# Capped attention: score products from fp32r parts, the softmax division moved behind the output product, and the value copies on ScalarE

### What is the reference?

```python
def _L1_attn_ref(tokens, norm_w, Wq, Wkv, Wo, q_gamma, k_gamma):
    x = _rmsnorm(tokens, norm_w)
    q = x @ Wq
    k, v = jnp.split(x @ Wkv, 2, axis=-1)
    q, k, v = (split(q), split(k), split(v))          # (b, heads, n, 64)
    q = _head_rmsnorm(q, q_gamma)                     # q / |q| * (gamma + 1) * 8
    k = _head_rmsnorm(k, k_gamma)
    sim = jnp.einsum('bhid,bhjd->bhij', q, k)
    sim = jnp.tanh(sim / SOFTCLAMP) * SOFTCLAMP       # SOFTCLAMP = 50
    attn = jax.nn.softmax(sim * DIM_HEAD ** (-0.5), axis=-1)
    out = jnp.einsum('bhij,bhjd->bhid', attn, v)
    out = out.transpose(0, 2, 1, 3).reshape(b, n, HEADS * DIM_HEAD)
    return out @ Wo
```

### What does the change do?

The queries and keys, scaled by their factor, are written as an upper part in fp32r and a lower part, the remainder, in fp32r, by two VectorE instructions that both read PSUM; ScalarE no longer takes part in the first four of these copies. A score product is three fp32r products added up in PSUM: upper by upper, lower keys by upper queries, upper keys by lower queries. The sums over keys are made as one column for each tile of 128 queries and head, with the summed exponentials as weights and a column of ones as moving data, into a small PSUM tile of their own. The undivided heads go straight into the output product, one head on each half of the rows and each into a bank of its own, in the same slot as the key sums; VectorE multiplies each head's product by the reciprocal of the sum (one number for a row) as it adds it to x, in eight instructions. The copies of the values out of PSUM move from VectorE to ScalarE, behind exp of slots 2 and 3 of each half. A half now has 14 uses of the banks in another order.

```diff
-        Q = sb("Q", [P, N])
-        K = sb("K", [P, N])
+        Q_hi = sb("Q_hi", [P, N], F32R)
+        Q_lo = sb("Q_lo", [P, N], F32R)
+        K_hi = sb("K_hi", [P, N], F32R)
+        K_lo = sb("K_lo", [P, N], F32R)
         prob = sb("prob", [P, 2, 2, 2, QW])
         pairs = sb("pairs", [P, 2, 2, QW])
         acc = sb("acc", [P, 2, 2, QW])
-        heads = sb("heads", [P, QW])
-        rec = sb("rec", [P, QW])
-        OT = sb("OT", [P, QW])
+        OT = sb("OT", [P, 2, QW])
+        rec = sb("rec", [P, 2, 8])
         psS = ps("psS", [P, 2, 2, QW])
         psO = ps("psO", [P, QW])
         psP = ps("psP", [P, 2, BANK])
+        psK = ps("psK", [P, 2, 8])
...
-                    pe.wait_ge(pp_out, use(g, i, 0) - 3)
+                    pe.wait_ge(pp_out, use(g, i, 0) - 2)
                 elif i % HALF == 2:
                     pe.wait_ge(pp_out, use(g, i, 0) - 1)
                 for k in range(2):
                     keys = slice(b * S + (2 * kp + k) * P, b * S + (2 * kp + k + 1) * P)
-                    for e in range(2):
-                        h = slice(64 * e, 64 * e + 64)
-                        last = nc.tensor.matmul(psS[:, k, e, :], K[h, keys], Q[h, b * S + qh * QW:b * S + (qh + 1) * QW],
-                                                start=True, stop=True)
+                    queries = slice(b * S + qh * QW, b * S + (qh + 1) * QW)
+                    for x, (keys_part, queries_part) in enumerate(((K_hi, Q_hi), (K_lo, Q_hi), (K_hi, Q_lo))):
+                        for e in range(2):
+                            h = slice(64 * e, 64 * e + 64)
+                            last = nc.tensor.matmul(psS[:, k, e, :], keys_part[h, keys], queries_part[h, queries],
+                                                    start=x == 0, stop=x == 2)
                 last.then_inc(s_ps, 1)
...
-            def key_sums(n, u, g, v):
-
-                bank(n)
+            def key_sums(g, v):
+
                 pe.wait_ge(sum_done, START + (KP - 1) * (g * UNITS + v))
+                pe.wait_ge(rec_done, unit(g, v) - 1)
                 if (g, v) == (0, 0):
                     pe.wait_ge(cleared, START + 2)
                 for e in range(2):
-                    last = nc.tensor.matmul(psP[64 * e:64 * e + 64, u % 2, :], m.ones[:, 0:64], acc[:, (v + 1) % 2, e, :],
-                                            start=True, stop=True)
-                last.then_inc(pp_ps, 1)
+                    for t in range(4):
+                        last = nc.tensor.matmul(psK[:, (v + 1) % 2, 4 * e + t:4 * e + t + 1],
+                                                acc[:, (v + 1) % 2, e, t * P:(t + 1) * P], m.ones[:, 0:1], start=True, stop=True)
+                last.then_inc(k_ps, 1)
 
             def project_out(n, u, g, v):
-                bank(n)
-                pe.wait_ge(ot_ready, unit(g, v) + 1)
+
+                bank(n + 1)
+                pe.wait_ge(heads_done, unit(g, v))
                 if v < 2:
                     pe.wait_ge(wo_in, START + (g + 1 + v) * 16)
                 for t in range(4):
-                    last = nc.tensor.matmul(psP[:, u % 2, t * P:(t + 1) * P], OT[:, t * P:(t + 1) * P], wo[:, :],
-                                            start=True, stop=True)
-                last.then_inc(pp_ps, 1)
+                    for e in range(2):
+                        h = slice(64 * e, 64 * e + 64)
+                        last = nc.tensor.matmul(psP[:, (u + e) % 2, t * P:(t + 1) * P], OT[h, (v + 1) % 2, t * P:(t + 1) * P],
+                                                wo[h, :], start=True, stop=True)
+                last.then_inc(pp_ps, 2)
...
                         queries_keys(use(g, i, 0), 0, b, 0)
                     elif p == 1:
-                        key_sums(use(g, i, 2), 2, g, 2 * half)
+                        key_sums(g, 2 * half)
+                        project_out(use(g, i, 2), 2, g, 2 * half)
                     elif p == 2:
-                        queries_keys(use(g, i, 4), 4, b, 3)
+                        queries_keys(use(g, i, 5), 5, b, 3)
                     elif p == 3:
-                        values_in(use(g, i, 6), 6, b, 1)
+                        values_in(use(g, i, 7), 7, b, 1)
                     elif p == 4:
                         transposes(use(g, i, 8), 8, groups + 1, 0, 1)
                     elif p == 5:
-                        key_sums(use(g, i, 9), 9, g, 2 * half + 1)
+                        key_sums(g, 2 * half + 1)
+                        project_out(use(g, i, 9), 9, g, 2 * half + 1)
                     elif p == 6:
-                        transposes(use(g, i, 11), 11, groups + 2, 1, 1)
+                        transposes(use(g, i, 12), 12, groups + 2, 1, 1)
                     elif p == 7:
-                        transposes(use(g, i, 12), 12, groups + 2, 1, 0)
+                        transposes(use(g, i, 13), 13, groups + 2, 1, 0)
                     values(g, i)
                     if p == 0:
                         queries_keys(use(g, i, 1), 1, b, 1)
                     elif p == 1:
-                        queries_keys(use(g, i, 3), 3, b, 2)
+                        queries_keys(use(g, i, 4), 4, b, 2)
                     elif p == 2:
-                        values_in(use(g, i, 5), 5, b, 0)
-                    elif p == 3:
-                        project_out(use(g, i, 7), 7, g, 2 * half)
+                        values_in(use(g, i, 6), 6, b, 0)
                     elif p == 5:
-                        transposes(use(g, i, 10), 10, groups + 1, 0, 0)
-                    elif p == 7:
-                        project_out(use(g, i, 13), 13, g, 2 * half + 1)
-            key_sums(use(PAIRS, 0, 0), 0, PAIRS, 0)
-            project_out(use(PAIRS, 0, 1), 1, PAIRS, 0)
+                        transposes(use(g, i, 11), 11, groups + 1, 0, 0)
+            key_sums(PAIRS, 0)
+            project_out(use(PAIRS, 0, 0), 0, PAIRS, 0)
...
-            def first_heads(i):
-                for j, x in enumerate((1, 0)):
-                    act.wait_ge(pp_ps, START + 7 + 2 * i + j)
-                    nc.scalar.activation((Q, K)[x][:, i * CH:(i + 1) * CH], psP[:, j, :], ACT.Copy, scale=fac[:, x:x + 1])\
-                        .then_inc(pp_out, 1)
-
-            act.wait_ge(factor_done, START + 2)
-            first_heads(0)
             for g in range(0, PAIRS):
                 for i in range(SLOTS):
-                    if (g, i) == (0, 1):
-                        first_heads(1)
                     act.wait_ge(s_ps, START + g * SLOTS + i + 1)
                     act.wait_ge(pv_ps, START + g * SLOTS + i - 1)
                     act.wait_ge(pair_done, START + g * SLOTS + i - 1)
@@ -1777,6 +1772,13 @@
                     act.wait_ge(tanh_done, START + g * SLOTS + i + 1)
                     nc.scalar.activation(prob[:, i % 2, :, :, :], prob[:, i % 2, :, :, :], ACT.Exp,
                                          scale=SOFTCLAMP * DH ** -0.5).then_inc(exp_done, 1)
+                    if i % HALF in (2, 3):
+                        u, b = 4 + i % HALF, 1 - i // HALF
+                        act.wait_ge(pp_ps, use(g, i, u) + 1)
+                        act.wait_ge(pp_out, use(g, i, u))
+                        t = b * TB + 4 * (u - 6)
+                        nc.scalar.activation(V[:, t:t + 4, :], psP[:, u % 2, :].rearrange("p (t f) -> p t f", f=P), ACT.Copy)\
+                            .then_inc(pp_out, 1)
 
         @block.gpsimd
         def _(pool):
@@ -1801,11 +1803,6 @@
                                         qk[:, tiles, :].rearrange("p t (h f) -> p t h f", f=DH),
                                         spread(rn[:, i, :, :], 3, DH), ALU.mult).then_inc(hat_done, 1)
 
-            def divide(reciprocal, projected):
-                pool.wait_ge(pp_out, reciprocal + 1)
-                pool.wait_ge(pp_ps, projected)
-                nc.gpsimd.tensor_tensor(OT[:, :], heads[:, :], rec[:, :], ALU.mult).then_inc(ot_ready, 1)
-
             def add_keys(g, i):
 
                 pool.wait_ge(pair_done, START + g * SLOTS + i + 1)
@@ -1815,7 +1812,7 @@
                 nc.gpsimd.tensor_tensor(a, a, pairs[:, i % 2, :, :], ALU.add).then_inc(sum_done, 1)
 
             nc.gpsimd.memset(acc[:, 1, :, :], 1.0).then_inc(cleared, 1)
-            nc.gpsimd.memset(heads[:, :], 0.0).then_inc(cleared, 1)
+            nc.gpsimd.memset(OT[:, 1, :], 0.0).then_inc(cleared, 1)
             for i in range(2):
                 squares(START + 2 * i + 2, 0, i, START + i)
                 norms(i, START + i)
@@ -1828,19 +1825,16 @@
                     groups = START + 2 + g * 4 + 2 * half
                     squares(use(g, i, 2), b, 0, groups)
                     norms(0, groups)
-                    divide(use(g, i, 2), use(g, i, 0) - 1)
                     add_keys(g, i + 1)
-                    normed(b, 0, groups, use(g, i, 0) - 1)
-                    squares(use(g, i, 5), b, 1, groups + 1)
+                    normed(b, 0, groups, use(g, i, 0))
```

(90 more changed lines are left out.)

### Where does the old version spend its time?

One profiled execution on the slowest core, in us unless ns is written; L12 is line 12 of the kernel. 1 busy time (PEld: TensorE's weight loads), 2 busy tenths in 40 slices (PEclk: granted clock), 3 DMA queues, 4 the chain that ended last, 5 costly groups with the idle time before them and its releaser, 6 DMA issues. The chain is left out here.

```text
span 3453.4 us, 93397 instructions
## 1 busy us (share of the span) xinstructions
PE 3084.5 (89%) x39684; PEld 1998.1 (58%) x39684; DVE 2514.4 (73%) x3458; ACT 2011.8 (58%) x3086; POOL 2451.2 (71%) x1630
## 2 busy tenths in 40 slices
PE   7999988978989899988898898999679999999899
PEld 3444444457767677776776676777434444444387
DVE  5666666657787787777778777777467777777677
ACT  4555555536666666666666666666346666666522
POOL 5444444469999998999889899998257777777600
PEclk8999999999999999999999999999889999999999
DMA  1000000022223222222322322222100000000001
GB/s 63 6 6 6 6 6 6 6 57 81 61 68 90 63 62 67 82 62 70 89 61 60 89 64 59 73 61 61 29 8 4 4 4 4 4 4 1 3 21 29
DMA packets 88955, 138.27 MB, mean 40 GB/s; under 512 B 19808, under 2 KB 36064, under 8 KB 87776
## 3 DMA queue, kind: packets, MB, share of 16 engines
q1 hardware_dynamic: 88544, 132.31, 14.2%
HBM read 30.53 MB, written 1.05 MB: 9 GB/s over the span
## 5 line engine op out<-in xcount | busy, mean ns | idle before, releaser
L1311 POOL TENSOR_TENSOR b_rn<-b_ss,minus_half 128x16 f32<-128x16 f32 x192 | 562.3, 2928 | 6.1
L510 POOL TENSOR_TENSOR a_prob<-a_prob,a_scale 128x1024 f32<-128x1024 f32 (+1 forms) x192 | 278.5, 1468 | 387.7 <-DVE a_scale L577 206.3
L1299 POOL TENSOR_TENSOR b_t<-b_t 128x1024 f32<-128x1024 f32 x192 | 456.8, 2379 | 125.4 <-DVE b_t L1152 123.5
L1775 ACT ACTIVATE c_prob<-c_psS 128x2048 f32<-128x2048 f32 x128 | 240.3, 1878 | 237.4 <-DVE c_pairs L1888 130.8
L1316 POOL TENSOR_TENSOR b_hat<-b_t,b_rn 128x1024 f32<-128x1024 f32 x192 | 365.7, 1905 | 13.7
L1815 POOL TENSOR_TENSOR c_acc<-c_acc,c_pairs 128x1024 f32<-128x1024 f32 x96 | 228.1, 2376 | 84.1 <-DVE c_pairs L1888 84.1
L446 ACT ACTIVATE a_prob<-a_psS,a_nmax 128x512 f32<-128x512 f32 (+3 forms) x384 | 219.8, 581 | 113.8 <-DVE a_nmax L551 112.5
L829 PE MATMUL b_psC<-ident,b_hat 128*128 128x128 f32 x1536 | 231.5, 282 | 58.5 <-ACT b_hid L1057 23.5
L1633 PE MATMUL c_psS<-c_Q,c_K 64*128 64x512 f32 x1032 | 261.8, 626 | 1.3 <-ACT c_Q L1763 0.8
L551 DVE TENSOR_REDUCE a_nmax<-a_psS 128x2 f32<-128x1024 f32 (+1 forms) x193 | 183.0, 948 | 105.1 <-PE a_psS L319 82.2
L1644 PE MATMUL c_psO<-c_prob,c_V 128*64 128x512 f32 x1024 | 246.8, 601 | 11.6 <-DVE c_heads L1877 11.6
(11 more groups left out here) (254 smaller groups left out, 7868.8 us busy)
## 6 DMA issues: line engine op xcount, KB each, us to landing
b_win<-b_v SPq DMA_DIRECT2D x576, 128.0 KB
b_win<-b_v SPq DMA_DIRECT2D x384, 64.0 KB
b_w_raw<-in_b_wqkv SPq DMA_DIRECT2D x5, 1536.0 KB, 7.8
b_wo<-in_b_wo SPq DMA_DIRECT2D x6, 512.0 KB, 3.4
e_w_gu<-in_e_gate_up SPq DMA_DIRECT2D x18, 128.0 KB, 2.0
b_w<-in_b_w SPq DMA_DIRECT2D x6, 341.0 KB, 3.3
a_wb<-in_a_wqkv SPq DMA_DIRECT2D x9, 192.0 KB, 2.3
a_wa<-in_a_wqkv SPq DMA_DIRECT2D x9, 192.0 KB, 2.3
```

Source lines behind the costliest of these rows:

```text
L510: nc.gpsimd.tensor_tensor(prob[:, i % 4, :, c * CH:c * CH + n], prob[:, i % 4, :, c * CH:c * CH + n], spread(scale[:, i % 2, c, :], 2, n), ...
L1299: nc.gpsimd.tensor_tensor(t1[:, x, :], t1[:, x, :], t2[:, x, :], ALU.add).then_inc(pchain, 1)
L1311: nc.gpsimd.tensor_tensor(rn[:, x, :], ss[:, x, :], m.minus_half[:, 0:H], ALU.pow).then_inc(pchain, 1)
L1775: nc.scalar.activation(prob[:, i % 2, :, :, :], psS[:, :, :, :], ACT.Tanh, scale=1.0 / SOFTCLAMP)\
```

### How long did it take before?

| | |
|---|---|
| time, median of 3 runs | 3444.0 us (3443.23 to 3448.87) |
| the profiled execution: its own time, its span | 3455.23 us, 3453.4 us |
| granted TensorE clock, mean over the span | 0.977 |
| busy share of the span: TensorE, VectorE, ScalarE, GpSimd | 89%, 73%, 58%, 71% |
| from 2700 to 3100 us (capped attention), mean of one: tanh, 128x2048 (73 of them) | 1878 ns |
| the same stretch: exp, 128x2048 | 1912 ns |
| the same stretch: reciprocal on VectorE, 128x512 (18) | 3355 ns |
| the same stretch: division on GpSimd, 128x512 (18) | 2194 ns |
| the same stretch: addition of the output product to x, 128x512 (18) | 671 ns |
| the same stretch: copy of values (18), of queries and keys with their factor (36) | 685 ns, 741 to 745 ns |

### Faster or slower?

New time over old: 1.0153, so slower.

| | before | after |
|---|---|---|
| median, runs beside each other | 3446.4 us | 3496.9 us (3495.7 to 3507.1) |
| ratio after to before, 95% interval | | 1.0153 (1.0125 to 1.018) |
| profiled execution, its time and span | 3455.23, 3453.4 us | 3507.14, 3505.3 us |
| first product of the capped attention to the first of the experts | 765.1 us | 808.7 us |
| one half (eight slots), mean of 13 inner halves | 44.60 us | 47.73 us |

The kernel became 50 us slower; 3422 us had been forecast, in a range of 3390 to 3452. Between the two profiled executions lie 51.9 us, and the changed stage carries 43.6 of them: 3.2 us in each of the 14 inner halves, 44.8 together, and nearly nothing in what is left of the stage. The other 8.3 us are the point at which the stage begins, 2508 us in one execution and 2517 in the other.

The account below looks back on a forecast made before the run. TensorE was taken to bound the capped attention. Per half, scores -2.8, key sums +1.1 and new waits +0.3 gave -1.4 us, times 16 -22; end -4 and start +4 left net -22: 3422 us, range 3390 to 3452.

Parts of the forecast that it names:

- two that VectorE loses: Capped attention, VectorE's work: two value copies go away, along with two reciprocals (6.7 us per half); no ScalarE cost given.
- 0.3 us of new waits in a half: Capped attention: two-pass copies and the longer output addition hold two PSUM banks longer, adding 0.3 us per half.
- full clock as given: Capped attention: TensorE sets the pace, busy 194 of 200 us at full granted clock.
- What counts is what happens to TensorE's time: Capped attention: removed 3.36 us reciprocals and 2.2 us divisions lie beside TensorE, only shortening waits of a few tenths.
- The scores, -2.8 us in a half: Capped attention scores: six fp32r passes replace four float32 passes, 1.37 us a slot for 1.7, 2.8 less per half.
- The way to the other side that the prediction held strongest: Scores: 64-row fp32r products not side by side, 2.7 us a slot, about +130 us, near 3560; slower overall 0.20.
- The key sums, +1.1 us: Capped attention key sums: 16 one-column records at 1.4 us replace four at 0.86, 1.1 us more per half.
- The output product: Capped attention output product: stays at eight passes if the two heads run side by side.
- about even: VectorE: loses reciprocals (6.7 us per half) and value copies, gains 1.6 us per output addition and four 0.75 us passes.
- The start of the stage: Start of capped attention: gains some 4 us because VectorE also does the first four copies, between routing steps.
- the end, from the last scores on: End of capped attention: loses the last reciprocal and division, -4 us.
- The prediction's -1.4 us in a half: Capped attention, sum per half: scores -2.8, key sums +1.1, new waits +0.3; times 16 gives -22 us.

### Why was the prediction wrong?

It forecast 3422 us, 22 us less than before; the kernel took 3497 us, 50 us more.

**The main cause.** The change puts a wait into ScalarE's list that closes a circle. The copy of the projected values stands behind exp of slot 2, so it waits for TensorE's projection, which comes behind the product with the values of slot 2. The tanh of slot 3 stands behind the copy, and the scores of slot 4 need that tanh. So neither engine can run ahead. ScalarE stood idle for 7.7 us ahead of the copy and TensorE for 2.5 us ahead of the scores, in all 16 halves, and behind each pause TensorE's granted clock fell to 0.5. With the copies one tanh later the pause was gone and the kernel took 3469 us, and with the copies back on VectorE 3473: 24 to 27 us of the 50. The copies alone, put into the old kernel, made the same pause, and the kernel 0.8% slower. The pause with its low clock is the largest term of the loss (see the sum below), but taking it away gives back less than it costs, since a wait of 1.6 us for GpSimd two slots later takes its place. The step that failed: the prediction had the copies only as two that VectorE loses, put their price on ScalarE at nothing, and allowed 0.3 us of new waits in a half where 3.0 us came. It had set ScalarE aside as 135 us busy in 200; ScalarE's list, which sets when the scores may start, was not read.

**The second cause, the clock.** The prediction took full clock as given, since the kernel before had 1.00 in the whole middle of the stage. The kernel after had 0.94 in a stretch of 200 us. It lost 2.49 us in a half, time that no single instruction is to blame for. The eight products of the key sums, each in two passes, are almost all weight loads with one column each. With 32 columns in them and nothing else changed they took the same time (1.97 against 1.95 us), but the clock no longer fell behind them, and behind the pause it fell in every second half only; the kernel took 3476 us, 21 us less. So this edit alone gives back about as much as moving the copies alone (the changed stage became 26 us shorter by it, and 23 or 17 us by the two ways of moving the copies), and the two do not add up: with both, the stage was 23 us shorter. The clock also fell behind waits of TensorE: behind the 2.5 us at slot 3, and, once the copies were out of the way, behind waits of up to 1.6 us for GpSimd that were followed by the key sums, with one column and, in 12 of 13 halves, with 32. In the old kernel with the new scores a wait of 1.9 us was followed by key sums of 512 columns, and there the clock fell in one of 14 halves. The Trainium skill, "TensorE: Matmul & The Clock Gate", section "HAM oscillation — how this bites in real kernels", describes the same pattern: a kernel whose TensorE waits in each round starts each round at the low clock, and pays for it every time. In its case the waits were of 3 to 5 us, on transfers; here 2.5 us were enough, 16 times over in the changed kernel, though not every time in the old kernel with the copies moved.

**"What counts is what happens to TensorE's time": half right.** TensorE was 97% busy, but a second list was nearly as tight. From the first squares of a half (2908.5 us in the kernel before) to the sum over slot 3 (done at 2933.1) GpSimd goes through its list in fixed order for nearly 25 us, of which it waits 1.9, and TensorE's key sums at slot 5 wait for its end. The old trace showed that wait:
```profile
2930.59 2.46 POOL L1815 TENSOR_TENSOR c_acc<-c_acc,c_pairs 128x1024 f32<-128x1024 f32 x1
...
2933.20 1.08 PE L1684 MATMUL c_psP<-c_acc,ones 128*64 128x512 f32 x4 [0.75 <-POOL c_acc L1815]
```
The prediction passed over it, and over 0.8 us of waiting for VectorE at slot 4, and priced a gain of 2.8 us in a half as if they would not grow. With the new scores alone in the old kernel a half took 44.78 us, where it had taken 44.60, and the kernel 3454 us: the whole gain went into waits, 1.1 us more for GpSimd and 1.4 more for VectorE. With GpSimd's sum of slot 3 moved ahead of its inverse norms as well, the same kernel took 3420 us. So the saving was real and held back by the order of another engine's list, which the change left as it was.

**The scores, -2.8 us in a half: right.** (Six passes of 0.23 us for four of 0.43 are 2.7.) A group of scores went from 1.92 to 1.59 us, so 0.33 us less in each of eight slots, 2.6 us. The two heads do run side by side in fp32r, 0.23 us for a pair of passes. The way to the other side that the prediction held strongest, passes one after the other and a time near 3560 us, did not happen (by its own terms, 133 us for the scores and 22 for key sums and waits on top of 3444, that time would have been near 3600). That tiles on different rows work at the same time is what the Trainium skill says in "TensorEngine Tiling (Array Packing)", section "Key Properties", and the trace agrees.

**The key sums, +1.1 us: too small.** 16 records took 1.88 us to the next group, against the 0.90 of the four they replaced: +1.0 for a unit, +2.0 for a half. The prediction had the bound of 1.9 us from rows of eight loads in 0.97 us, and then went below it, to 1.4, on the idea that one column is cheaper than 128. It is not: the loads follow each other by 0.117 us with one column and by 0.119 with 32. The Trainium skill, "TensorE: Matmul & The Clock Gate", section "LDWEIGHTS (loading the stationary operand)", puts a load of 128 columns at 128/1.2, about 107 ns, whatever the rows. By that 16 loads are an estimated 1.7 us; the measured 1.88 decides.

**The output product: right. VectorE: not "about even".** Two heads on halves of the rows cost 1.09 us, as one product did before. VectorE's work fell from 33.5 to 29.7 us in a half. The terms of the prediction come to 2 us less, not to nothing; beyond them the additions of exponentials that are meant for GpSimd became shorter (1.99 to 1.46 us on average), and the eight instructions of an output addition took 0.34 us each where 0.28 had been taken. In the kernel's time this does not show: the waits of TensorE's products in the kernel after end with ScalarE alone. The start of the stage took about 4 us more up to the first scores (15.7 against 20.2 us), as forecast, but the first half then took as much less, which was not; the end, from the last scores on, took 3.8 us less (20.4 against 16.6), as forecast.

**The sum.** In an inner half: the pause 2.5, one smaller wait on the same circle 0.5, low clock 2.3 (by what the groups at low clock grew), key sums 2.0, scores -2.6, and -1.6 for two old waits that TensorE, now late, no longer meets. That is 3.1 us, as measured (47.73 less 44.60, the mean of 13; the mean of all 14 inner halves is 3.2 us more than before). The 14 inner halves make 44.8 us, the start and the first half together nothing, the last half 2.5 and the end -3.8: 43.5 us, as the stage's 43.6. The prediction's -1.4 us in a half had 0.3 for the first two terms, nothing for the third, and half of the fourth. With the copies behind the next tanh, 32 columns in the key sums and GpSimd's sum ahead of its norms, a half took 42.42 us, and the kernel 3413 us where the kernel before took 3452 beside it: the change was usable, and its placing lost the time.

What stays open: why the clock fell behind the key sums in 6 of 13 halves of the changed kernel and not in the others, and behind the same pause of 2.45 us in all halves of that kernel but in 8 and 7 of 13 where the key sums had 512 or 32 columns. The runs show what can make it fall, not from which amount on. Not run either: GpSimd's exchange alone in either kernel, and the last kernel with one column in the key sums, so whether it still needs its 32 columns is not shown.

### What carries over to other kernels?

When a copy moves to an engine with time to spare, follow the circle before counting the time: what does the copy wait for, what stands behind it in that engine's list, and who waits for that? Place it behind the work that the bottleneck needs next. When a bottleneck gets shorter, the small waits in its old trace are the places where the next list takes over; here 0.75 us became 1.9 us, and two exchanged lines of another engine were worth 2.0 us in a half of the old kernel with the new scores, and 3.8 us in a half of the changed kernel with later copies and 32 columns, low clock included (33 and 47 us between the medians). And a row of products with one moving column, above all beside a wait, can cost the clock of the products behind it, which no row of busy time shows.

### What did the runs show of the hardware?

- 16 weight loads of 128x128 in float32 with one moving column took 1.95 us, and with 32 columns 1.97 us. Behind those of one column, with no wait right before them, the granted clock went to 0.5 in 6 of 13 halves; behind those of 32 columns with no wait right before them, in none.
- fp32r products on 64 rows, two heads on different rows and in different PSUM banks, ran side by side: a pair each 0.23 us, against 0.43 us for one of the two passes of a float32 pair.
- Pauses of TensorE of 2.5 us, once in 47.7 us, were enough for the clock to fall behind each of them in the changed kernel; in two other kernels the same pauses had it fall behind 8 and 7 of 13. At low clock the eight loads of 0.97 us took 1.78 us.
